# Graph layer kernel: edge lists made between the steps of the first projection, and a smaller descriptor reserve

## What was changed

One phase, `prepare_and_project`, takes the place of `prepare_edges` and this call of `node_tables`. The projection has 49 steps and reads x from the input; four row buffers in place of two. Each engine calls `lists(n)` once in step n, with a piece of the edge work. The masks and turned lists have eight buffers in place of two, the slot counts are made with compares and sums of 117 x 16 x 98 elements on DVE in place of 64 + 4 products on PE, and the flags are computed on 117 x 16 elements in place of 1 x 1872. `graph_norm` reads x from the input too. In `switch_experts` the weights of tile i+3 are asked for before the rows of tile i+4. The reserve in SBUF for the descriptors of GpSimd's transfers is set to 8192 bytes a partition.

```diff
-def prepare_edges(nc, c, x, src, dst, dist, dr):
+def prepare_and_project(nc, c, x, src, dst, dist, weights, dr, q):
+    AT_LAST, AT_LASTF, AT_WIDE, AT_LESS, AT_EDGE, AT_SPREAD, AT_SLOTS = 1, 4, 5, 6, 7, 8, 9
+    AT_ROWS, AT_BATCH, AT_TURN, AT_STORE = 11, 12, 13, 14
+    AT_ENDS, AT_NEXT, AT_FLAG, AT_FSTORE = 31, 33, 36, 38
...
             @block.sync
...
+                for n in range(NST):
+                    s = n % 2
+                    sp.wait_ge(s_ln, n + 1)
+                    sp.dma_start(two(dr["ln"], n), xln[:, n % XR, :, :]).then_inc(s_sl[n % XR], 16)
+                    if n + XR < NST:
+                        load(n + XR)
+                    sp.wait_ge(s_evd, 2 * n + 2)
+                    sp.wait_ge(s_eva, 2 * n + 2)
+                    sp.dma_start(two(dr["kv"], n), row[:, s, :, :]).then_inc(s_st[s], 16)
+                    lists(n)
...
             @block.tensor
...
+                    elif 0 <= b < NIT:
+                        s = b % 2
+                        pe.wait_ge(s_rel, b + 1)
+                        if b >= 2:
+                            pe.wait_ge(s_out, b - 1)
+                        pe.transpose(pt[s][:, 0:TBS], f[0:TBS, s, 0, :], c.ident[0:TBS, 0:TBS])
+                        pe.transpose(pt[s][:, P:P + TBS], rel[0:TBS, s, :], c.ident[0:TBS, 0:TBS])
+                        pe.transpose(pt[s][:, 2 * P:2 * P + TBS], natd[0:TBS, s, :],
+                                     c.ident[0:TBS, 0:TBS]).then_inc(s_turn, 1)
+                turn(0)
+                for n in range(NST):
+                    product(n, 0)
+                    if n + 1 < NST:
+                        turn(n + 1)
+                    lists(n)
+                    product(n, 1)
...
             @block.vector
...
+                def slots():
...
+                    for j in range(2):
+                        own(v.tensor_tensor(past[cols, :, :],
+                                            half[cols, j, :].unsqueeze(2).to_broadcast([TBS, NIT, NBLK]),
+                                            pt[0][cols, 0:NBLK].unsqueeze(1).to_broadcast([TBS, NIT, NBLK]), ALU.is_ge))
+                        own(v.tensor_reduce(fcol[cols, j, :], past[cols, :, :], AX.X, ALU.add))
...
+                for n in range(NST):
+                    if n + 2 < NST:
+                        stats(n + 2)
+                    if n:
+                        copy(n - 1, 1)
+                    if n + 2 < NST:
+                        norm(n + 2)
+                    copy(n, 0)
+                    lists(n)
+                copy(NST - 1, 1)
@@ switch_experts, SyncE
                     sp.wait_ge(s_y, i + 1)
+                    if i + WR < TILES:
+                        weights(i + WR)
                     if i + R < TILES:
                         rows(i + R)
-                    if i + WR < TILES:
-                        weights(i + WR)
@@ graph_program
-        phase(prepare_edges, c, a["x"], a["src"], a["dst"], a["edge_attr3_1x1"], dr)
         with Scope(nc, "sum0") as s:
-            acc = s.sb("acc", [P, NB + 1, 264])
-            phase(node_tables, c.ident, "qkv", dr["x"],
-                  [(0, a["L0_gnn_WQ"]), (D, a["L0_gnn_WK"]), (2 * D, a["L0_gnn_WV"])], 3 * D, dr["kv"],
-                  ln_out=dr["ln"], q=acc)
+            acc = s.sb("acc", [P, NBLK + 1, 264])
+            phase(prepare_and_project, c, a["x"], a["src"], a["dst"], a["edge_attr3_1x1"],
+                  [(0, a["L0_gnn_WQ"]), (D, a["L0_gnn_WK"]), (2 * D, a["L0_gnn_WV"])], dr, acc)
...
-    nc = _bacc.Bacc("TRN2", target_bir_lowering=False, num_devices=1)
+    nc = _bacc.Bacc("TRN2", target_bir_lowering=False, num_devices=1, dynamic_dma_scratch_size=8192)
```

More of the change, by code:

```diff
@@ L74, in sems @@
     return [nc.alloc_semaphore(name=f"{tag}_{n}") for n in names]
-def prepare_edges(nc, c, x, src, dst, dist, dr):
[L81 to L91, removed]
+def prepare_and_project(nc, c, x, src, dst, dist, weights, dr, q):
+    NPAD, HALF_T, PR = NE - E, NT // 4, 20
+    PC = NPAD // PR
+    NC, RW, NST, R2, XR, PB = 3 * D, D + 264, NBLK // 2, 2 * P, 4, 8
+    REST = N - (NBLK - 1) * P
+    AT_LAST, AT_LASTF, AT_WIDE, AT_LESS, AT_EDGE, AT_SPREAD, AT_SLOTS = 1, 4, 5, 6, 7, 8, 9
+    AT_ROWS, AT_BATCH, AT_TURN, AT_STORE = 11, 12, 13, 14
+    AT_ENDS, AT_NEXT, AT_FLAG, AT_FSTORE = 31, 33, 36, 38
+    assert PR * PC == NPAD and AT_FSTORE + 4 < NST - XR and NST % XR == 1
+    (s_w, s_c, s_own, s_bn, s_sd, s_ln, s_tp, s_xt, s_mm, s_evd, s_eva, s_go, s_zero) = sems(
+        nc, "front", "weights", "consts", "dve", "stats", "std", "normed", "turned", "xT", "product", "copied_dve",
+        "copied_act", "go", "cleared")
+    s_x = sems(nc, "front", *[f"rows{r}" for r in range(XR)])
+    s_st = sems(nc, "front", "stored0", "stored1")
+    s_sl = sems(nc, "front", *[f"ln_stored{r}" for r in range(XR)])
+    (s_fill, s_side, s_pad, s_last, s_pown, s_lastf, s_wide, s_less, s_edge, s_spread, s_t, s_rows, s_f, s_rel, s_mask,
+     s_turn, s_out, s_ends, s_endw, s_fin, s_fl, s_flw, s_list) = sems(
+        nc, "prep", "filled", "side", "padded", "last_loaded", "dve", "last_float", "last_wide", "compared", "edges",
+        "edges_wide", "tiles", "rows", "floats", "rel", "masks", "turned", "copied", "ends", "ends_written",
+        "ends_loaded", "flags", "flags_written", "lists_written")
+    s_n = sems(nc, "prep", "gathered0", "gathered1")
+    s_b = sems(nc, "prep", *[f"batch_stored{r}" for r in range(PB)])
+    with Scope(nc, "front") as m:
+        w = m.sb("w", [P, 2, NC])
+        xin = m.sb("xin", [P, XR, 2, D])
+        st = m.sb("st", [P, 2, 6])
+        mv = m.sb("mv", [P, 2, 2, 2])
+        sd = m.sb("sd", [P, 2, 2, 2])
+        eps = m.sb("eps", [P, 1])
+        xln = m.sb("xln", [P, XR, 2, D])
+        xT = m.sb("xT", [P, 2, 2, R2])
+        row = m.sb("row", [P, 2, 2, RW])
+        tail = m.sb("tail", [PR, 2, PC], I32)
+        ftail = m.sb("ftail", [PR, PC])
+        first = m.sb("first", [1, 1], I32)
@@ L95, in prepare_edges @@
         lastf = m.sb("lastf", [1, NT // 2])
-        less = m.sb("less", [P, 4, Q4])
+        less = m.sb("less", [P, 2, HALF_T])
         iend = m.sb("iend", [P, 1], I32)
         edge = m.sb("edge", [P, 3])
-        islot = m.sb("islot", [P, NS], I32)
-        fslot = m.sb("fslot", [P, NS])
-        Z = m.sb("Z", [P, NS + 1])
+        diag = m.sb("diag", [P, P])
         icol = m.sb("icol", [P, NIT], I32)
-        fcol = m.sb("fcol", [P, 5, NIT])
+        half = m.sb("half", [P, 2, NIT])
+        past = m.sb("past", [P, NIT, NBLK])
+        fcol = m.sb("fcol", [P, 6, NIT])
         tcol = m.sb("tcol", [P, NIT], I32)
-        brow = m.sb("brow", [1, NS], I32)
-        bfl = m.sb("bfl", [1, NS + 1])
-        keep = m.sb("keep", [1, NS])
+        bcol = m.sb("bcol", [P, NIT], I32)
         whole = m.sb("whole", [P, NIT])
         cont0 = m.sb("cont0", [P, NIT])
+        cont1 = m.sb("cont1", [P, NIT])
+        both = m.sb("both", [P, 2, NIT])
+        flag = m.sb("flag", [P, 4, NIT])
         nat = m.sb("nat", [P, 2, 3, P], I32)
@@ L114, in prepare_edges, with landed @@
         ne = m.sb("ne", [P, 2, P])
[L115 to L125, removed]
+        mask = m.sb("mask", [P, PB, MW])
+        tsrc = m.sb("tsrc", [P, PB, P], I32)
+        trel = m.sb("trel", [P, PB, P])
+        tdist = m.sb("tdist", [P, PB, P])
+        pT = [m.ps(f"pT{i}", [P, 512]) for i in range(2)]
+        pq = [m.ps(f"pq{i}", [P, 1024]) for i in range(2)]
+        pt = [m.ps(f"pt{i}", [P, 512]) for i in range(2)]
+        two = lambda ap, n: ap[n * R2:n * R2 + R2, :].rearrange("(k p) d -> p k d", p=P)
+        by_slot = lambda a: a.rearrange("a (i p) -> (a p) i", p=TBS)
+        cols = slice(0, TBS)
+        FILLS = 9
+        def landed(n):
+            return (n // XR + 1) * 16 + (16 if n == NST - 1 else 0)
         with nc.Block() as block:
@@ L129, in _, with load @@
             def _(sp):
+                def load(n):
+                    if n < NST - 1:
+                        sp.dma_start(xin[:, n % XR, :, :], two(x, n)).then_inc(s_x[n % XR], 16)
+                    else:
+                        sp.wait_ge(s_zero, 1)
+                        sp.dma_start(xin[:, n % XR, 0, :], x[n * R2:n * R2 + P, :]).then_inc(s_x[n % XR], 16)
+                        sp.dma_start(xin[0:REST, n % XR, 1, :], x[n * R2 + P:N, :]).then_inc(s_x[n % XR], 16)
+                for c0, ap in weights:
+                    sp.dma_start(w[:, :, c0:c0 + D], ap.rearrange("(c p) n -> p c n", p=P)).then_inc(s_w, 16)
+                for n in range(XR):
+                    load(n)
                 sp.dma_start(dr["dst"][0:1, 0:E], dst.rearrange("(a e) -> a e", a=1)).then_inc(s_pad, 16)
@@ L147, in _ @@
[L147 to L159, removed]
@@ new lines, in _ @@
+                sp.dma_start(by_row(dr["prev"][0:1, E + 1:NE - PC + 1]), tail[0:PR - 1, 1, :]).then_inc(s_pad, 16)
+                sp.dma_start(dr["prev"][0:1, NE - PC + 1:NE], tail[0:1, 1, 0:PC - 1]).then_inc(s_pad, 16)
```

(228 more changed lines are left out.)

328 lines of the change are left out of this document (39 added, 289 removed).

## What the kernel has to compute

```python
edge_index = jnp.stack([src, dst])
x = x + gnn0(_layernorm(x), WQ, WK, WV, W_out, ..., edge_index)      # attention over edges
x = x + ffn0(_layernorm(x)[None], ...)[0]                            # 8 experts, top 2
x = x + gnn1(_layernorm(x), edge_attr3_1x1, W, w_att_src, w_att_dst, src, dst)
x = x + ffn1(_layernorm(x)[None], ...)[0]                            # switch: 8 experts, top 1

def gnn0(x, ...):
    q, k, v = (x @ WQ), (x @ WK), (x @ WV)                           # 8 heads of 32
    score = einsum(q[dst], k[src]) / sqrt(32)
    alpha = softmax of score over the edges of each dst
    out = segment_sum(alpha * v[src], dst) @ W_out + b_out
    h = out + x
    return gelu(graph_norm(h))
```

## Where the time went without the edit

| | |
|---|---|
| time before, median of 3 | 9777.61 us (9747.33 to 9784.01) |
| the profiled execution: its time | 9764.34 us |
| its span | 9762.6 us |
| TensorE clock granted, mean | 0.804 |
| busy: PE / DVE / ACT / POOL | 7210.5 / 5815.3 / 3418.2 / 4453.2 us |
| edge preparation | 2.9 to 182.9 us |
| first projection | 182.9 to 536.5 us |
| PE busy between 320 and 400 us | 69.41 of 80 us, clock 1.00 |

### Its profile

How to read it: one execution, slowest core, us unless ns; L and a number is a source line. 1 busy time by engine, 2 the same in 40 slices (tenths; PEclk the granted TensorE clock), 3 DMA queues, 4 the chain that set the end, 5 groups by cost and what they waited for, 6 DMA issues and landing times. The chain is left out here.

```text
span 9762.6 us, 128144 instructions
## 1 busy us (share of the span) xinstructions
PE 7210.5 (74%) x33600; PEld 5239.6 (54%) x33600; DVE 5815.3 (60%) x16050; ACT 3418.2 (35%) x10075; POOL 4453.2 (46%) x4446
## 2 busy tenths in 40 slices
PE   3878888888888888445944677777777777669993
PEld 1555655555555656345733444454445444557772
DVE  3467777777777778752124566666656666752332
ACT  0256665666666664323422111111111121222220
POOL 2045555555555553062044566666666666430004
PEclk6988888889898889757977677777777777669996
DMA  4455555555555555454345333333333333335555
GB/s 141 160 150 155 155 156 151 154 153 159 157 159 155 151 156 134 139 164 130 119 148 167 84 83 84 86 84 86 84 83 86 85 85 85 91 124 170 172 175 158
DMA packets 813876, 1274.13 MB, mean 131 GB/s; under 512 B 274566, under 2 KB 585110, under 8 KB 812734
## 3 DMA queue, kind: packets, MB, share of 16 engines
q0 software_dynamic: 272448, 833.22, 30.8%
q1 hardware_dynamic: 540755, 432.95, 14.8%
HBM read 1070.02 MB, written 211.92 MB: 131 GB/s over the span
## 5 line engine op out<-in xcount | busy, mean ns | idle before, releaser
L687 POOL DMA_INDIRECT att_kv<-kv,att_idx x1872 | 1864.5, 996 | 1792.0 <-issue 1343.9
L687 POOL DMA_INDIRECT gat_att_vst<-ft,gat_att_idx x1872 | 1872.9, 1001 | 1234.1 <-issue 662.0
L765 PE MATMUL gat_att_pag<-gat_att_msg,gat_att_S 128*128 128x260 f32 x3744 | 1413.6, 515 | 29.3 <-issue 9.0
L723 PE MATMUL att_pqd<-sum_acc,att_ST 128*128 x3744 | 1115.3, 425 | 378.2 <-ACT att_ST L809 300.2
L765 PE MATMUL att_pag<-att_msg,att_S 128*128 128x264 f32 x3744 | 1176.2, 441 | 34.9 <-DVE att_msg L971 19.5
L809 ACT CAST gat_att_ST<-gat_att_pST 128x256 bf16<-128x256 f32 x936 | 347.8, 372 | 2088.4 <-remote 1096.4
L723 PEld LDWEIGHTS att_pqd<-sum_acc,att_ST 128*128 128x128 f32 x3744 | 761.4, 210 | 564.1 <-issue 443.7
L765 PEld LDWEIGHTS gat_att_pag<-gat_att_msg,gat_att_S 128*128 128x128 f32 x3744 | 857.8, 254 | 331.2 <-issue 152.6
L765 PEld LDWEIGHTS att_pag<-att_msg,att_S 128*128 128x128 f32 x3744 | 706.2, 210 | 321.0 <-issue 128.4
L720 PEld LDWEIGHTS gat_att_pqd<-sum_ed,gat_att_ST 128*128 128x128 bf16 x5616 | 330.3, 105 | 895.4 <-issue 814.8
L720 PE MATMUL gat_att_pqd<-sum_ed,gat_att_ST 128*128 x5616 | 373.7, 171 | 582.1 <-ACT gat_att_ST L809 380.9
(11 more groups left out here) (474 smaller groups left out, 11915.0 us busy)
## 6 DMA issues: line engine op xcount, KB each, us to landing
sexp_w<-in_L_ffn_w_dram SPq DMA_DIRECT2D x112, 1024.0 KB
att_kv<-kv,att_idx POOLq DMA_INDIRECT x1872
gat_att_vst<-ft,gat_att_idx POOLq DMA_INDIRECT x1872
top_row<-tok SPq DMA_DIRECT2D x106, 256.0 KB
ytok<-top_y SPq DMA_DIRECT2D x106, 256.0 KB
kv<-qkv_row SPq DMA_DIRECT2D x50, 520.0 KB
sexp_row<-stok SPq DMA_DIRECT2D x56, 260.0 KB
sy<-sexp_y SPq DMA_DIRECT2D x56, 256.0 KB
```

The costliest lines, as they stand in the source:

```text
L687: pool.indirect_dma_start(row, None, rows_t, IndirectOffsetOnAxis(ap=idx[:, k, 2 * p + i:2 * p + i + 1], axis=0)).then_inc(s_g[p % R], 16)
L723: t = pe.matmul(pqd[p % 2][:, i * D:i * D + D], lhs, acc[:, bass.ds(b + 1, 1), 0:D], start=True, stop=True)
L765: t = pe.matmul(pag[p % 2][:, 0:AW], S[:, gs % RG, 2 * p + i, :], msg[:, p % 2, i, :], start=(i == 0), stop=(i == 1))
```

## Expected

The prediction took edge preparation as a chain of small steps and the projection as bound by PE. Merging, 187 minus 32, saves about 155 us, the switch experts about 10 more: 9612 us, range 9560 to 9690 us.

## Timing with the edit

Faster: a run takes 2.1% less time than it did.

The changed kernel took 9559.03 us (median of 9 runs, 9542.75 to 9609.38), the kernel before 9774.35 us (median of 10, 9747.33 to 9820.92): ratio 0.9786, 95% interval 0.9763 to 0.9808. The profiled execution took 9540.09 us, its span 9538.4 us.

The account below looks back on a forecast made before the run.

Parts of the forecast that it names:

- The merge: Before the edge phase: 180 us of edge preparation and one 7 us step leave the path; minus 32, about 155 us saved.
- The length of a step: Projection: one step takes about 6.8 us, 50 steps from 194.8 us to the end, bound by PE.
- What the lists put back: Projection steps: work put back by merging, 32 us, set against the 187 us gained.
- PE's transposes: Merged projection: 48 small transposes on PE, at most 0.40 us each cold, about half that warm, some 10 us.
- gathers that come late: Merged projection: four gathers plus landing, 8 to 9 us, against about one 7 us step; 1 us a batch, 16 us.
- 6 us on the slot counts: Merged projection: the slot counts put 6 us of work back.
- The switch experts: PE's 65.8 us of waits in 30 places are late weights; asking earlier gains about 10 us, if bandwidth isn't the limit.
- The descriptor reserve: Edge phases: the smaller reserve should cost nothing, since few gathers are in flight.
- a rival of 370 us: GpSimd waits for descriptor space, 0.1 us on each of 3744 gathers, ending near 9985 us; slower by over 0.5%: chance 0.05.
- The sum: Whole kernel: about 155 us saved before the edge phase and about 10 us in the switch experts, giving 9612 us.

## Looking back

### Why the prediction was right, and where its sum was off

**The merge.** The forecast said that edge preparation leaves the path and that some of it comes back as longer steps. Right: with lists and projection in separate phases again, and nothing else undone, the edge phase began at 470.4 us, with the merge at 334 to 335 us on the same chip. By the start of that phase the merge is worth 136 us there, and 131 us on a second chip (475.1 against 343.9 us). It is the main cause of the 215 us.

**The length of a step, the term that failed.** The forecast took the 6.8 us of a step as set by PE, because PE was busy 69.4 of 80 us, and carried it over unchanged. The missing 10.6 us were the sign: PE was not the limit. The step was a ring through SP. SP issued the load of the next rows behind the store of K and V; that store waited for copies on DVE; these stood on DVE behind the stats of the rows last loaded; and these waited for that load. The kernel before shows it in its waits between 200 and 530 us:

```profile
DVE qkv_st L396 <- DMA qkv_xin<-xs: 154.8, 47, 5.5
...
PE qkv_pT L490 <- DVE qkv_xln L409: 42.1, 47, 3.0
```

DVE waited 3.3 us for x in each step, and PE 0.9 us for the normed rows. With four row buffers the load that stands behind a store is for the fourth step ahead and no longer for the second, so DVE doesn't wait for it: with that as the only difference, in the kernel with separate phases, the projection took 276.1 us against 327.8 us, 5.63 against 6.69 us a step, 52 us (on two chips, but on the chip of the 6.69 us the kernel with four buffers and norm two steps ahead took 5.62 us). PE was then busy 100 of 100 us, against 87.5. This is the second cause. The forecast had read "four row buffers in place of two" as a detail. With steps of 5.6 us, and with what the lists put back, its own sum would have come to 155 + 49 x 1.2 - 12 = 202 us for this stretch, where 195.7 us were measured (1.2 us is 6.8 less 5.6; the 12 us are what the put-back below exceeds its forecast of 32 us by).

**What the lists put back.** Forecast 32 us, measured 44 us: from first to last product the merged projection took 319.7 us, and 275.6 us without lists. (The three other profiles of a merged kernel have 314 to 324 us, so 38 to 48 us.) The make-up was wrong. The forecast put 26 us on the sixteen batches (10 us for PE's transposes, 16 us for gathers that come late) and 6 us on the slot counts. The stores of K and V come 5.6 us apart in a step with no list work; by their distances in the changed kernel's timeline the slot counts cost 13.4 - 5.6 = 8 us and the sixteen batches 98.1 - 16 x 5.6 = 8.5 us in all. Late gathers cost little: PE stood idle 2.7 of the 103 us of the batches. Some 25 us more lie at the stores of single elements, which the forecast left out, nearly 12 us at the pair block and keep and 13 us at the four flags, and 2 us elsewhere. SP's timeline around two of them (start us, us, line, transfer):

```profile
96.43 0.45 SPq L198 DMA_DIRECT2D block<-front_bcol  x1
96.92 2.33 SPq L200 DMA_DIRECT2D keep<-front_fcol  x1
99.29 1.84 SPq L228 DMA_DIRECT2D ln<-front_xln  x1
...
282.29 0.44 SPq L222 DMA_DIRECT2D flag<-front_flag  x1
282.78 7.43 SPq L228 DMA_DIRECT2D ln<-front_xln  x1
290.26 0.47 SPq L163 DMA_DIRECT2D front_xin<-in_x_dram  x1
```

The transfer behind a flag store takes SP 6.8 to 7.7 us to issue, three times of four (2.3 us behind the first), against 0.47 us elsewhere, and the load of x stands behind it. In a second profile of the same kernel these were 6.2 to 7.6 us. After the pair at 96 us (block and keep) DVE stood still for 11.08 us, by its own timeline:

```profile
117.05 0.75 DVE L375 BATCH_NORM_STATS2 front_st<-front_xin 128x6 f32<-128x256 f32 x2 [11.08 <-DMA front_xin<-in_x_dram]
```

and on PE's timeline the product that needed what DVE had not yet copied out:

```profile
118.92 7.27 PE L281 MATMUL front_pq<-front_w,front_xT 128*128 128x512 f32 x16 [8.89 <-DVE front_row L398]
```

This stop cost PE a second time. Its granted clock was 0.50, the lower level, from 118 to 122 us, right behind the 8.89 us in which it did nothing, and these sixteen products took 7.27 us, where the same sixteen take 5.33 us at 104 us.

The Trainium skill, page "DMA: Bandwidth & Descriptors", section "Rules for kernel authors", says that a transfer whose last dimension is not contiguous becomes one descriptor for each element. By that a flag store of 1872 elements is 1872 descriptors; the trace agrees, since between 268 and 309 us, with four of them (7488 elements), it has 7768 packets under 512 bytes among 11508, and the DMA share is 0.99 at only 128 GB/s, against 0.44 at 159 GB/s from 315 to 335 us, where 128 packets are so small. No run took these stores out, so their 25 us rest on the distances in one timeline. The window with the four flag stores:

```profile
268.00:309.00 41.00, 31.58 (x110) 18.24 (x108) 15.80 (x54) 7.02 (x19) 0.00 (x0) 1.00 0.99 128
```

**The switch experts.** Forecast 10 us from earlier weights, measured 23 us by the two profiles, and 40 us on another chip, where the order was put back alone (898.9 us for the phase against 854.5 to 859.8 us). The reading that PE's 65.8 us of waits, put down to "issue", were late weights is borne out: they fell to 1.5 us, and came back as 76.6 us with the old order. But PE's waits for rows grew from 47.0 to 103.9 us, so the waits were for the most part exchanged. Between the same two products, 885 and then 862 us apart, PE's idle time fell by 13.5 us (73.7 to 60.2 us), and the other 10 us are the same products made in less time, 801.8 in place of 811.7 us, at a granted clock of 0.99 in place of 0.98. On the other chip it is 21 us of idle time and 19 us of products (820.4 to 801.8 us, clock 0.97 to 0.99). The forecast counted the wait alone, at 0.8 us a place, which is the time of one issue; that the weights also no longer stand behind the 256 KB of the rows is likely, but no run shows it.

**The descriptor reserve.** Forecast to cost nothing, against a rival of 370 us. Put alone into the old kernel it measured 1.0015 (1.0003 to 1.0027) of the time: no gain, a cost of about 15 us at the edge of what can be measured, and nothing like the rival's size. The changed kernel runs with 16 KB as well, and it was not slower so (0.9728 of the time before on one chip, against 0.9743 with 8 KB on another, intervals overlapping).

**The sum.** 136 us of merge, 52 us of row buffers and 8 us left over (one step of 50, 5.6 to 6.7 us, is in it) make the 195.7 us of the first stretch, though the first two were measured on other chips; 23 us are the order of the switch loads. On one chip three kernels give the same sum: the edge phase began at 530.7 us in the kernel before with 8 KB, at 475.1 us with four row buffers, 49 steps and x from the input, but separate phases, and at 343.9 us in the changed kernel, so 56 and 131 us. The forecast's misses didn't cancel. It left out a gain of 59 us in the steps and 13 us in the switch experts, and 12 us of what the lists put back; together that is 60 us by the profiles (50 us by the median times), and it brought the time to the lower end of the range. The 20 us less in the first edge phase and the 18 us more behind it cancel. They are not explained: on the two other chips the six kernels with new code took 3264 to 3275 us for that phase and the old one with 8 KB 3286 us; the stretch behind it took 715 to 738 us, the old one's 728 us among them. That graph norm now reads x from the input has thus shown no effect.

### What to carry to other kernels

An engine that is busy 87% at full clock isn't yet the limit: look for the wait that comes back once in each step, follow it once round, and see whether it passes through a queue that issues in order. There a load stands behind a store that waits for the load before it; more row buffers let the load be asked for steps ahead, for space in SBUF alone (here 4 KB a partition for the rows and as much for the normed rows). When small work is moved into the gaps of a big loop, price its transfers too: by the timeline, stores of single elements cost more here than all the batches (25 against 8.5 us), as they hold up the loads queued behind them. And an "issue" wait of PE that comes back every other tile is worth reading as a late load. When such a wait is cured, add up the waits of all kinds before and after: another can take its place.

### What was not expected of the hardware

- Behind a scattered store of 1872 single elements SP needed up to 7.66 us to issue a plain 256 KB store that takes 0.47 us elsewhere.
- The same kernel took 9774 us on the chips of the first timing and 9909 to 9912 us on those of the experiments, with the same granted clock to 1% (0.804 in the profile of the first, 0.796 to 0.809 in the runs of the others). The ratio of the changed kernel to it moved from 0.9786 to 0.9743.
- PE took 48 more transposes and still had 100.3 of 103 us busy in the stretch of the batches, at clock 0.98.
